# A fused mixer and FFN block: the FFN starts two steps later, with a second item in steps 13 and 15

## What was changed

The FFN's 16 items are placed by a table, with up to two in a step: before, item f ran in step f+2; now items 0 to 8 run at the end of steps 4 to 12, items 9 and 10 in step 13, item 11 in step 14, items 12 and 13 in step 15, and items 14 and 15 in steps 16 and 17 as before. The loads of FFN weights and scales follow them. On VectorE, `conv(block_of(2, 1))` is moved from step 3 to step 2, and the low half of item 16, the second x item of step 3, is made there after `decayed_gram(1)`; GpSimd waits for it instead of for the decayed gram. On ScalarE the first tap of B and C in even steps now stands ahead of the two copies to high halves of the next step's x items.

```diff
 NRING = 15
 NSPLIT = 8
 FFN_ITEMS = 16
-FFN_FROM = 2
+HEAD, MIDDLE, END = 0, 1, 2
+FFN_PLACES = ((4, END), (5, END), (6, END), (7, END), (8, END), (9, END), (10, END), (11, END), (12, END), (13, HEAD), (13, END), (14, END), (15, HEAD), (15, END), (16, END), (17, END))
 DIRECT = 4
 COL_CB = G * 10 * TAPS
 COL_NW = COL_CB + G * 10
@@ -64,7 +65,7 @@
 WARM = 10
 NFB = 3
 AHEAD = 2
-BY_VECTOR = (3, 7)
+BY_VECTOR = (3, 7, 16)
 HI_BY_GPSIMD = (5, 6)
 
 
@@ -132,6 +133,16 @@
 def exponents_by_vector(g, half):
 
     return g < 2 and half == 1
+
+
+def ffn_at(s, where):
+
+    return [f for f in range(FFN_ITEMS) if FFN_PLACES[f] == (s, where)]
+
+
+def ffn_before(s, where):
+
+    return sum(place < (s, where) for place in FFN_PLACES)
 
 
 def block_of(u, p):
...
                 sp.dma_start(d_row[:, :], d_in.partition_broadcast(P)).then_inc(row_in, 16)
                 for n in range(8, NRING):
                     weights(n)
-                gate_scale(0)
                 sp.wait_ge(rows_stored, 16)
                 decay_rows(1)
-                gate_scale(1)
                 for s in range(1, UNITS):
                     if s == 4:
                         sp.dma_start(down_row[:, :], down_s.partition_broadcast(P)).then_inc(down_row_in, 16)
+                    for j in range(FPROJ // 2):
+                        if FFN_PLACES[2 * j][0] == s + 1:
+                            gate_scale(j)
                     ahead = [n for n in step_items(s + 1) if n >= NRING + AHEAD]
                     if s == 1:
                         for n in range(NRING, NRING + AHEAD):
                             weights(n)
                     for n in ahead:
                         weights(n)
-                    if s % 2 == 0:
-                        if 2 <= (s - FFN_FROM + 2) // 2 < FPROJ // 2:
-                            gate_scale((s - FFN_FROM + 2) // 2)
-                    elif 2 <= (s + 1) // 2 < G:
+                    if s % 2 and 2 <= (s + 1) // 2 < G:
                         decay_rows((s + 1) // 2)
 
...
                     pool.dma_start(dst, src).then_inc(wf_in[w % NFB], 16)
 
                 def ffn_loads(s):
-                    f = s - 1 - FFN_FROM
-                    if 0 <= f < FFN_ITEMS and ffn_weight(f) is not None and ffn_weight(f) + NFB < NFW:
-                        ffn_load(ffn_weight(f) + NFB)
+                    for w in range(NFB):
+                        if max(2, FFN_PLACES[ffn_weight_item(w)][0] - 2) == s:
+                            ffn_load(w)
+                    for w in range(NFW - NFB):
+                        if FFN_PLACES[ffn_weight_item(w)][0] + 1 == s:
+                            ffn_load(w + NFB)
 
                 def decayed(u):
 
@@ -480,22 +492,19 @@
                 low(6)
                 low(8)
                 low(9)
-                ffn_load(0)
                 decayed(0)
                 low(10)
                 low(11)
-                ffn_load(1)
                 low(12)
                 low(13)
                 low(14)
-                ffn_load(2)
                 for s in range(2, UNITS - 1):
                     b, c = s - 1, s - 2
                     ahead = step_items(s + 1)
                     if s % 2 == 0:
                         if s == 2:
                             low(ahead[0])
-                            decayed(b)
+                            pool.wait_ge(lo_dve, 3)
                         for n in ahead[s == 2:6]:
                             low(n)
...
                     ahead = step_items(s + 1)
                     if s % 2 == 0:
                         silu_conv(block_of(b, 1))
+                        for f in ffn_at(s - 1, END):
+                            ffn_silu(f)
+                        first_tap(BLOCKS * (a // 2))
                         for n in ahead[0:2]:
                             high(n)
-                        first_tap(BLOCKS * (a // 2))
                         first_tap(block_of(a, 0))
                         silu_conv(BLOCKS * (a // 2))
                         squares(c)
@@ -732,7 +743,8 @@
                         silu_conv(block_of(b, 1))
                         if s == 3:
                             high(20)
-                        ffn_silu(s - 1 - FFN_FROM)
+                        for f in ffn_at(s - 1, END):
+                            ffn_silu(f)
                         squares(c)
                         first_tap(block_of(a, 1))
...
                 gated(0)
                 conv(block_of(2, 0))
                 y_split(0)
+                conv(block_of(2, 1))
                 x_dt_prev(1)
                 x_dt_own(1)
                 skip(1)
                 exponents(1)
                 decayed_gram(1)
+                low(16)
                 for s in range(3, UNITS):
                     a, b, c = s, s - 1, s - 2
                     if s % 2 == 0:
@@ -1051,6 +1065,8 @@
                         gated(c)
                         conv(block_of(a, 0))
                         y_split(c)
+                        for f in ffn_at(s, MIDDLE):
+                            ffn(f)
                         conv(block_of(a, 1))
                         x_dt_prev(b)
                         x_dt_own(b)
@@ -1058,9 +1074,8 @@
                     else:
                         scale_prev(c)
                         add_skip(c)
-                        if s == 3:
-                            conv(block_of(2, 1))
-                        ffn(s - 1 - FFN_FROM)
+                        for f in ffn_at(s - 1, END) + ffn_at(s, HEAD):
+                            ffn(f)
                         gated(c)
                         conv(block_of(a, 0))
                         grams(b // 2)
@@ -1070,7 +1085,8 @@
                         x_dt_prev(b)
                         x_dt_own(b)
                         skip(b)
-                        ffn(s - FFN_FROM)
+                        for f in ffn_at(s, END):
+                            ffn(f)
                         decayed_gram(b)
                         decayed_gram(s)
...
                     pe.wait_ge(*loaded(at))
                     if g == 0:
                         pe.wait_ge(full_done, 2)
-                    after(pe, f_free, 2 * g - FFN_FROM)
+                    after(pe, f_free, ffn_before(2 * g, HEAD))
                     after(pe, gram_done, g)
                     if g > 0:
                         wait_hi(pe, at)
@@ -1234,7 +1250,7 @@
                 def gram(g):
 
                     pe.wait_ge(bc_silu, g + 1)
-                    after(pe, f_free, 2 * g + 1 - FFN_FROM)
+                    after(pe, f_free, ffn_before(2 * g + 1, MIDDLE))
                     c_own = bc[:, T + CHALO - OWN:T + CHALO]
                     pe.matmul(pbc[:, 0:OWN], bc[:, prev], c_own, start=True, stop=True)
                     pe.matmul(pbc[:, OWN:2 * OWN], bc[:, own], c_own, start=True, stop=True).then_inc(gram_mm, 1)
@@ -1263,8 +1279,8 @@
 
                 def ffn(f):
 
-                    s = f + FFN_FROM
-                    if s % 2 and s < UNITS:
+                    s, where = FFN_PLACES[f]
+                    if s % 2 and s < UNITS and where == END:
                         pe.wait_ge(gram_done, s // 2 + 1)
                     elif s < UNITS:
...
                         project(a, 1)
                         y_transposes(c)
                         gate(b)
+                        for f in ffn_at(s, MIDDLE):
+                            ffn(f)
                         x_transposes(b, prev)
                         x_transposes(b, own)
                         put_out(c)
                         from_prev(b)
-                        ffn(s - FFN_FROM)
+                        for f in ffn_at(s, END):
+                            ffn(f)
                     else:
                         project(a, 0)
+                        for f in ffn_at(s, HEAD):
+                            ffn(f)
                         from_own(c)
                         project(a, 1)
                         y_transposes(c)
@@ -1386,19 +1407,20 @@
                         gate(b)
                         x_transposes(b, prev)
                         x_transposes(b, own)
-                        ffn(s - FFN_FROM)
+                        for f in ffn_at(s, END):
+                            ffn(f)
                         put_out(c)
                         from_prev(b)
 
                 u, v = UNITS - 1, UNITS - 2
                 x_transposes(u, prev)
                 x_transposes(u, own)
-                ffn(UNITS - FFN_FROM)
+                ffn(FFN_ITEMS - 2)
                 gate(u)
                 from_own(v)
                 from_prev(u)
                 y_transposes(v)
-                ffn(UNITS + 1 - FFN_FROM)
+                ffn(FFN_ITEMS - 1)
                 from_own(u)
                 put_half(v, 0)
```

## What the kernel has to compute

```python
xn = layernorm(x)                                   # x: 4 x 256 x 512
gate, xBC, dt = split(xn @ in_proj_w.T)             # 8192 | 8192+2048 | 128
x, B, C = split(silu(causal_conv4(xBC)))            # 4 taps, a bias
dt = softplus(dt + dt_bias); Adt = -exp(A_log)*dt
# state space scan over 256 tokens, 128 heads of 64, 8 groups of B and C
y = scan(x*dt, Adt, B, C) + D*x
y = group_rms(y * silu(gate)) * norm_w
s = y @ out_proj_w.T
hidden = silu(xn @ gate_w.T) * (xn @ up_w.T)        # FF = 1792
out = x_in + s * silu(hidden @ down_w.T)
```

## Where the time went without the edit

| | before |
|---|---|
| time, median of 3 runs (range) | 317.15 us (317.15 to 317.77) |
| profiled execution | 319.55 us |
| its slowest core's span (core 1) | 318.0 us |
| spans of the 8 cores | 310.5 to 318.0 us |
| TensorE busy | 302.7 us (95%) |
| VectorE / ScalarE / GpSimd busy | 243.5 / 248.6 / 248.8 us |
| share of the chain that ended last: TensorE / DMA / VectorE | 78% / 8% / 6% |
| DMA busy, tenths, slices 3 to 11 of 40 (24 to 95 us) | 9 in every one |
| DMA busy, tenths, slices 12 to 33 | 0 to 9, nine of them at 6 or less |
| step 3: `add_skip` of unit 1 ends on VectorE / TensorE starts `from_own` of unit 1 | 59.82 us / 60.57 us |
| step 15 begins its grams on VectorE | 282.13 us |

### Its profile

One profiled execution on the slowest core, in us unless ns is written; L12 is line 12 of the kernel. 1 busy time (PEld: TensorE's weight loads), 2 busy tenths in 40 slices (PEclk: granted clock), 3 DMA queues, 4 the chain that ended last, 5 costly groups with the idle time before them and its releaser, 6 DMA issues.

```text
span 318.0 us, 7806 instructions; the slowest of 8 cores (310.5 to 318.0 us)
## 1 busy us (share of the span) xinstructions
PE 302.7 (95%) x2292; PEld 266.3 (84%) x2292; DVE 243.5 (77%) x545; ACT 248.6 (78%) x432; POOL 248.8 (78%) x138
## 2 busy tenths in 40 slices
PE   6899799999789999999999999999999999999895
PEld 5799598888768989898988989898989889897574
DVE  3697798978394788849894888879887888689842
ACT  2458967998699996999789996999699968993120
POOL 3474599695999719997799949996999959995900
PEclk9999999999979999999999999999999999999996
DMA  6979999999995699939994699959981997000000
GB/s 165 321 224 321 223 286 335 336 318 289 309 328 195 197 331 276 397 117 309 309 360 187 226 311 302 398 166 298 384 299 30 302 388 257 23 1 2 3 0 33
DMA packets 19624, 75.98 MB, mean 239 GB/s; under 512 B 2176, under 2 KB 3328, under 8 KB 18304
## 3 DMA queue, kind: packets, MB, share of 16 engines
q1 hardware_dynamic: 17712, 64.41, 62.7%
q0 software_dynamic: 1728, 11.01, 11.2%
q10 hardware_dynamic: 144, 0.07, 0.1%
HBM read 75.15 MB, written 0.33 MB: 237 GB/s over the span
## 4 chain that ended last, share of the span: by engine, by line
PE 78%; DMA 8%; DVE 6%; issue 4%; ACT 2%; SPq 1%; DVEq 0%; POOL 0%; ACTq 0%; POOLq 0%
PE p_x L1146 26%; PE p_g L1166 11%; PE p_o L1180 10%; DMA w_raw<-in_w_items 6%; PE p_y L1260 4%; PE p_y L1251 4%; PE p_bc L1278 4%; PE p_bc L1126 3%; PE p_bc L1129 3%; PE p_x L1200 2%; PE p_bc L1200 2%; PE p_t_prev L1217 2%; PE p_t L1224 2%; PE p_t L1217 2%; DMA x_tok<-in_x 1%
## 5 line engine op out<-in xcount | busy, mean ns | idle before, releaser
L423 POOL TENSOR_TENSOR w_lo<-w_raw,w_hi 128x1024 fp32r<-128x1024 f32 (+1 forms) x95 | 223.6, 2382 | 10.4 <-DVE decay L794 6.4
L535 ACT ACTIVATE w_hi<-w_raw 128x1024 fp32r<-128x1024 f32 (+1 forms) x95 | 95.9, 1046 | 8.2 <-DMA w_raw<-in_dt_w 4.2
L779 DVE SCALAR_TENSOR_TENSOR x_conv<-p_x,param_cols,x_conv 128x255 f32<-128x255 f32 (+2 forms) x192 | 77.6, 472 | 3.8 <-ACT x_conv L547 3.3
L1146 PE MATMUL p_x<-xn_hi,w_hi 128*128 128x256 f32 x256 | 74.8, 292 | 0.6 <-DVE x_conv L779 0.6
L1146 PE MATMUL p_x<-xn_hi,w_lo 128*128 128x256 f32 x256 | 72.3, 283 | 0.0
L1146 PE MATMUL p_x<-xn_lo,w_hi 128*128 128x256 f32 x256 | 72.3, 282 | 0.0
L1146 PEld LDWEIGHTS p_x<-xn_hi,w_hi 128*128 128x128 f32 x256 | 48.8, 191 | 1.6 <-issue 0.7
L1146 PEld LDWEIGHTS p_x<-xn_lo,w_hi 128*128 128x128 f32 x256 | 49.0, 191 | 0.1
L1146 PEld LDWEIGHTS p_x<-xn_hi,w_lo 128*128 128x128 f32 x256 | 48.9, 191 | 0.0
L547 ACT ACTIVATE x_conv<-p_x,param_cols 128x256 f32<-128x256 f32 x64 | 32.4, 556 | 15.2 <-PE p_x L1146 14.8
L578 ACT ACTIVATE decay<-decay,dt_by_token 128x128 f32<-128x128 f32 x104 | 31.7, 391 | 0.9 <-DMA decay<-cum_rows_dram 0.9
(11 more groups left out here) (209 smaller groups left out, 605.6 us busy)
## 6 DMA issues: line engine op xcount, KB each, us to landing
w_raw<-in_w_items SPq DMA_DIRECT2D x104, 512.0 KB, 13.0
decay<-cum_rows_dram SPq DMA_DIRECT2D x7, 1024.0 KB, 7.0
ffn_w<-in_gate_t POOLq DMA_DIRECT2D x4, 896.0 KB, 11.7
ffn_w<-in_up_t POOLq DMA_DIRECT2D x4, 896.0 KB, 10.8
ffn_w<-in_down_t POOLq DMA_DIRECT2D x3, 1024.0 KB, 10.9
ffn_scale<-in_gate_s SPq DMA_DIRECT2D x4, 224.0 KB, 20.0
x_tok<-in_x SPq DMA_DIRECT2D x2, 256.0 KB, 3.7
ffn_w<-in_down_t POOLq DMA_DIRECT2D x1, 512.0 KB, 10.8
```

The lines of the kernel that those rows point to most:

```text
L423: pool.tensor_tensor(lo_ring[n % NRING][:, cs], raw(n)[:, cs], hi_of(n)[:, cs].bitcast(F32), ALU.subtract).then_inc(lo_pool, 1)
L535: act.activation(hi_of(n)[:, cs], raw(n)[:, cs], ACT.Copy).then_inc(hi_act, 1)
L779: dve.scalar_tensor_tensor(dst[:, s:], src[:, 0:n - s], cw[:, col, TAPS - 1 - s:TAPS - s], dst[:, s:], ALU.mult, ALU.add).then_inc(taps, 1)
L1146: last = pe.matmul(bank[:, t * T:(t + 1) * T], w[:, ks], a[:, k, :], start=k == 0 and m == 0, stop=k == KH - 1 and m == 2)
```

## Measured

Change in run time: +0.61%.

The kernel became slower: 319.55 us against 317.08 us (medians of 14 timed executions each). The estimate of the ratio on record is a little under the quotient of these medians: 1.0061, 95% interval 1.0039 to 1.0084, which leaves out 1. The forecast was 315.0 us. In some executions the cores of one die show a lower granted clock and take longer, as one of 350.95 us did after the change, which the ratio leaves out, and as nearly all did on the chip of the first four experiments, of which only cores 4 to 7, on the other die, are compared.

A forecast was written before the change was run, and what follows sets the result against it. TensorE was taken to bound the kernel from about 89 to 282 us without a wait, so gains lay only before that. Sum: 317.15 - 6.1 + 3.1 + 0.7 = 314.9 us; predicted 315.0 us, range 311.8 to 317.8 us.

The forecast's parts named there:

- steps 13 and 15 put more of the down projection on VectorE, about 0.7 us in all: Late steps with two FFN items: extra VectorE work was to add about 0.7 us to the kernel.
- 6.1 us were to be had: TensorE's standstill in steps 3 and 4, with slower products behind it: some 6.1 us, nearly all expected to go.
- two small waits: Step 3: two smaller TensorE waits of 0.6 and 0.7 us, counted in the 6.1 us to be had.
- the stall of 3.2 us in step 4: Step 4: first tap stood behind a copy waiting for a late weight load, costing TensorE 3.2 us through VectorE.
- 1.6 us of slower clock: Step 4: the 12 gate products behind the wait took 4.38 instead of 2.75 us, the granted clock being lower.
- The new wait of `from_own` in step 3: Unit 1: add_skip 2.3 us later, TensorE 1.6 us sooner with 0.8 us of slack, giving a new 3.1 us wait.
- The low half: Step 2 on VectorE: an added low half, about 1.2 us, part of the 2.3 us delay of add_skip.
- the convolution: Step 2 on VectorE: conv(2,1), 2.42 us less 1.34 us idle, part of the 2.3 us delay of add_skip.
- The prediction's way to slower: Strongest slower case: three losses together give about 320 us, part of them 318 us; slower by over 0.2%: chance 0.14.
- a lower clock in step 3: Slower case, first term: the new wait in step 3 lowers the clock too, 1.6 us.
- half of the stall left: Slower case, second term: the tap's stall goes only half, so 2.5 us stay.
- the hold-up of steps 13 and 15: Slower case, third term: VectorE holds up steps 13 and 15 by 1 us more.

The follow-up runs named there:

- the first four experiments: Kernel before, only late places (319.6 us) or tap (313.4); change, second items in steps 5, 8 (341.98, whole kernel) or 12, 13 (315.5); others slowest of cores 4-7.

## Afterwards

### Why the prediction was wrong

The main cause of the slower kernel is the late placing of the FFN items, with two each in steps 13 and 15, which the prediction priced at 0.7 us. It costs 2.6 us in every core, and 4.2 us where the granted clock falls behind it. In the old kernel with only the late places, steps 10 to 15 took 89.1 us instead of 86.5; with the second items placed early instead, they took 86.5 us again; and with three of item 10's four tiles left unsplit, TensorE's wait of 1.8 us before step 14 went to 0.6 us and these steps became 1.2 us shorter. The failing step was "steps 13 and 15 put more of the down projection on VectorE, about 0.7 us in all". I had the right engine and counted its extra work against its idle time in the step as a whole. But before, an item that needs 0.7 us of VectorE ended step 13; now one that needs 1.8 us does, and TensorE's B and C of step 14 need the same bank at once. TensorE also comes to them sooner, as item 10 is four transposes (0.6 us) where item 11 was eight products (2.1 us). The 1.2 us that VectorE was spared with the three tiles unsplit came off TensorE's wait in full. Of the 2.6 us some 0.5 us lie outside this wait and the slower start behind it; no run splits them further.

The second step that failed took the gain from one core of one profiled execution. That 6.1 us were to be had (two small waits, the stall of 3.2 us in step 4 and 1.6 us of slower clock) was true of that core: the cores with the stall did gain, net of what the change costs early, 3.2 to 4.2 us in steps 1 to 4 (forecast: 3.0). But four of eight cores had no stall and lost 2.0 us there, and the time is that of the slowest core. The profiled execution of before, 319.55 us with a slowest core at 318.0 us, was worse than all 14 timed ones, whose median is 317.08 us. So the slowest core of a usual execution ends lower, near 315.5 us if the 1.55 us between span and time hold, and has less to gain. (In six executions of the kernel before on another chip, whose cores are on record, the slowest took 314.7 to 317.2 us and the time was 1.5 to 1.6 us more.) After, the short cores end at 311.2 + 4.6 = 315.8 us, and with the clock loss at 317.4 us; four cores of eight had it in the profiled execution, at 316.9 to 318.1 us. In the other timed executions after the change, the one of 350.95 us left out, the slowest core took 316.2 to 319.4 us.

The new wait of `from_own` in step 3 was forecast at 3.1 us and measured 1.5 us. The low half (1.2 us) and the convolution (2.4 us less 1.3 us idle) came as priced. Mis-sized was the work between them: eight exponent instructions took 1.65 us instead of 3.12 us, since a subtraction of GpSimd that had held up the first of them for 1.5 us now ended within 0.2 us of their start. On the other hand 0.4 us for GpSimd's low halves in step 4 came on top.

The stall of step 4 went as forecast, in every core. The first tap alone does that: with nothing else changed, no core had it, steps 1 to 4 took 53.0 to 53.9 us in the four cores that can be compared (the others ran at a lower granted clock), and the slowest of them ended 3.0 us earlier. The delay of the FFN relieved the DMA queues too (from 40 to 90 us a weight load landed in 13.2 us, median, against 17.9 us before, on core 0), but was not needed for it, and its price is the 2.0 us of missing filler and the late loss.

The prediction's way to slower came out at about 320 us, near the measured 319.55 us, but that is luck: two of its three terms, a lower clock in step 3 and half of the stall left, did not come, and the third, the hold-up of steps 13 and 15, was 1.7 us there in all and measured 2.6 to 4.2 us.

### What to carry to other kernels

Before a gain is booked from a stall, look at the stall in every core and compare the profiled execution's time with the timed ones: a cost laid on all cores weighs in full, a gain in some of them only up to the next slowest. Work moved to a later step should be priced at its place in the list of the engine that answers it: count what that engine must do from there to the next release that the critical engine waits for, and not its idle share of the step. And when two remedies for one stall come in one change, try the cheap one alone first.

### What the runs showed of the hardware

One instruction of VectorE can stand until GpSimd's ends. The eight exponent instructions, min/median/max in ns, before (core 1) and after (core 0):

```profile
L813 DVE TENSOR_SCALAR decay<-decay,dt_by_token x8: 272/274/1752, 54.1 to 56.9; 128x128 f32<-128x128 f32 x8
```

```profile
L825 DVE TENSOR_SCALAR decay<-decay,dt_by_token x8: 280/283/285, 53.6 to 55.0; 128x128 f32<-128x128 f32 x8
```

GpSimd's timeline before, core 1, and after, core 0:

```profile
53.31 2.43 POOL L423 TENSOR_TENSOR w_lo<-w_raw,w_hi 128x1024 fp32r<-128x1024 f32 x1
```

```profile
46.59 7.15 POOL L432 TENSOR_TENSOR w_lo<-w_raw,w_hi 128x1024 fp32r<-128x1024 f32 x3
```

Before, the first of the eight took 1,752 ns, from about 54.1 to 55.8 us, and GpSimd's subtraction ran to 53.31 + 2.43 = 55.74 us. It was so in all eight cores: the first instruction took 1.57 to 1.76 us and ended 0.1 us after GpSimd's. After, GpSimd ended at 46.59 + 7.15 = 53.74 us, 0.16 us behind the start of the first, and all eight took 0.28 us. With VectorE's old order put back, GpSimd ended 0.9 to 1.1 us behind that start, and the first took 1.00 to 1.15 us. The Trainium skill, page "SBUF — State Buffer", section "Who interferes with whom", says that VectorE's `tensor_scalar` can enter a two-port mode that contends with GpSimd, and that whoever issues first has the shared pair for the whole instruction while the other is blocked. The trace agrees: one instruction is late by what is left of GpSimd's, the seven behind it not at all.

The clock did not answer the same wait in the same way. A wait of 1.8 us before step 14 was followed by a granted clock of about 0.5 in four of eight cores of the change and not in the other four, in one of eight cores when VectorE's old order was put back, and in none of cores 4 to 7 with only the late places. Where the wait was 0.6 us, with three tiles left unsplit, it came in none of eight. It costs 1.6 us where it comes. At the lower level eight products that take 0.90 us took 1.76 us. The Trainium skill, page "TensorE: Matmul & The Clock Gate", Part 1, has two levels, 1.2 and 2.4 GHz; the 1.76 us fit that.
